# Attention softmax: the maximum's subtraction moved into the exponential's bias

### What is the reference?

```python
B, S, _ = hs.shape            # 16, 100, 512
Q = (hs @ q_w + q_b).reshape(B, S, H, HD).transpose(0, 2, 1, 3)
K = (hs @ k_w + k_b).reshape(B, S, H, KPH).transpose(0, 2, 1, 3)
V = (hs @ v_w + v_b).reshape(B, S, H, KPH).transpose(0, 2, 1, 3)
scores = jnp.einsum('bhsk,bhtk->bhst', Q[..., :KPH], K) / math.sqrt(KPH)
attn = jax.nn.softmax(scores, axis=-1)
ao = jnp.einsum('bhst,bhtv->bhsv', attn, V)
...
mla_out = ao @ o_w + o_b
probs = jax.nn.softmax(mla_out @ router_w + router_b, axis=-1)
topw, topi = jax.lax.top_k(probs, TOPK)
```

### Which lines change?

VectorE's reduction writes the negated maximum, and its subtraction goes. ScalarE takes the exponential of each head by itself (eight instructions of 100 columns for a half in place of one of 800), straight from the score banks in PSUM, with the head's negated maximum as the bias. The factor 1/4 of the scores moves from the exponential into the q bias-add on VectorE. What waited for the subtraction to have read the score banks now waits for the exponential.

```diff
@@ -228,7 +228,7 @@
         V = [place(f"V{i}", [S, H, KPH + 1]) for i in range(2)]
         att = [place(f"att{i}", [S, HB, S]) for i in range(2)]
         attT = [place(f"attT{i}", [S, HB, S]) for i in range(2)]
-        smax = [place(f"smax{i}", [S, HB]) for i in range(2)]
+        nsmax = [place(f"nsmax{i}", [S, HB]) for i in range(2)]
         den = place("den", [S, H])
         ao = place("ao", [S, H, KPH])
         aoT = place("aoT", [P, NB, S])
@@ -371,7 +371,6 @@
         v_sb = sem("v_sb")
         sc_ps = sem("sc_ps")
         smax_done = sem("smax_done")
-        sub_done = sem("sub_done")
         att_exp = sem("att_exp")
         attT_ps = sem("attT_ps")
         attT_sb = sem("attT_sb")
@@ -827,9 +826,14 @@
                     .then_inc(attT_sb, 1)
 
             def exponentials(t, u):
-                act.wait_ge(sub_done, 2 * t + u + 1)
-                act.activation(att[u][:, :, :], att[u][:, :, :], ACT.Exp, scale=float(KPH) ** -0.5) \
-                    .then_inc(att_exp, 1)
+                act.wait_ge(smax_done, 2 * t + u + 1)
+
+                if not (isinstance(t, int) and t == 0):
+                    act.wait_ge(attT_ps, 2 * t - 1 + u)
+                for h in range(HB):
+                    ins = act.activation(att[u][:, h, :], bank[2 * u + h // 4][0:S, (h % 4) * S:(h % 4 + 1) * S], ACT.Exp,
+                                         bias=nsmax[u][:, h:h + 1])
+                ins.then_inc(att_exp, 1)
 
             def hsT_to_sbuf(b):
                 act.wait_ge(hsT_ps, b + 1)
@@ -1094,7 +1098,7 @@
                 if do.cur:
 
                     if do.prev:
-                        pe.wait_ge(sub_done, 2 * t)
+                        pe.wait_ge(att_exp, 2 * t)
                     for c in range(KC):
                         m = nc.tensor.matmul(bank[2][0:S, 0:LAT], hsT[:, c, :], wv[:, c, :], start=(c == 0),
                                              stop=(c == KC - 1))
@@ -1144,7 +1148,7 @@
                     pe.wait_ge(chosen_done, t - 1)
                     pe.wait_ge(lg_sb, t - 1)
                     if do.cur:
-                        pe.wait_ge(sub_done, 2 * t + 1)
+                        pe.wait_ge(att_exp, 2 * t + 1)
                     nc.tensor.matmul(rank_bank[:, 0:E], before[0:S, 0:S], chosen[:, :], start=True, stop=True)
                     nc.tensor.matmul(rank_bank[:, E:2 * E], ones[0:S, 0:S], chosen[:, :], start=True, stop=True) \
                         .then_inc(rank_ps, 1)
@@ -1423,18 +1427,11 @@
 
                 view = [bank[2 * u + i][0:S, 0:4 * S].rearrange("s (h n) -> s h n", h=4) for i in range(2)]
                 dve.wait_ge(sc_ps, 2 * t + u + 1)
+                if not (isinstance(t, int) and t == 0):
+                    dve.wait_ge(att_exp, 2 * t - 1 + u)
                 for i in range(2):
-                    ins = dve.tensor_reduce(smax[u][:, 4 * i:4 * i + 4], view[i], axis=AX.X, op=ALU.max)
+                    ins = dve.tensor_reduce(nsmax[u][:, 4 * i:4 * i + 4], view[i], axis=AX.X, op=ALU.max, negate=True)
                 ins.then_inc(smax_done, 1)
-                dve.wait_ge(smax_done, 2 * t + u + 1)
-
-                if not (isinstance(t, int) and t == 0):
-                    dve.wait_ge(attT_ps, 2 * t - 1 + u)
-                for i in range(2):
-                    ins = dve.tensor_tensor(att[u][:, 4 * i:4 * i + 4, :], view[i],
-                                            smax[u][:, 4 * i:4 * i + 4].rearrange("s (h o) -> s h o", o=1)
-                                            .to_broadcast([S, 4, S]), ALU.subtract)
-                ins.then_inc(sub_done, 1)
 
             def attend(t, p, do):
                 if do.route:
@@ -1452,8 +1449,8 @@
                 if do.cur:
                     dve.wait_ge(qk_ps, t + 1)
                     for g in range(NB):
-                        ins = dve.tensor_scalar(qT[:, g, :], bank[4][:, g * S:(g + 1) * S], qbT[:, g:g + 1], None,
-                                                ALU.add)
+                        ins = dve.tensor_scalar(qT[:, g, :], bank[4][:, g * S:(g + 1) * S], qbT[:, g:g + 1],
+                                                float(KPH) ** -0.5, ALU.add, ALU.mult)
                     ins.then_inc(q_sb, 1)
                     for g in range(NB):
 
```

### What does the profiler show before the change?

The page is one execution under the profiler, slowest core; times in us unless marked ns, Lnnn a source line. Parts: engine busy times, 40 slices in busy tenths (PEclk is TensorE's granted clock), DMA queues, the critical chain, the costliest instruction groups (busy, mean ns, idle before and its releaser), DMA issues.

```text
span 1221.6 us, 21010 instructions
## 1 busy us (share of the span) xinstructions
PE 1102.6 (90%) x6788; PEld 903.8 (74%) x6788; DVE 887.0 (73%) x2068; ACT 548.3 (45%) x1068; POOL 262.2 (21%) x219
## 2 busy tenths in 40 slices
PE   3599999986999989999999938999999999999993
PEld 3466666654666667777887728999998998998993
DVE  3555555536999977878877738887888888888881
ACT  1244444335666613333323316564565565556550
POOL 1160000004666620222222220111111111111111
PEclk9899999997999999999999958999999999999997
DMA  7542233218992000000012448878868868778854
GB/s 205 143 149 97 97 97 97 97 49 267 382 382 81 0 12 9 24 25 27 27 27 55 117 132 268 248 215 245 261 199 253 252 205 262 230 227 244 241 144 124
DMA packets 124079, 189.77 MB, mean 155 GB/s; under 512 B 35032, under 2 KB 36284, under 8 KB 123976
## 3 DMA queue, kind: packets, MB, share of 16 engines
q1 hardware_dynamic: 113544, 170.09, 42.0%
q0 software_dynamic: 10496, 19.18, 8.2%
HBM read 137.02 MB, written 55.49 MB: 158 GB/s over the span
## 4 chain that ended last, share of the span: by engine, by line
PE 65%; DVE 14%; SPq 5%; DMA 5%; issue 5%; ACT 3%; POOL 1%; DVEq 1%; ACTq 0%; POOLq 0%
PE bank L998 7%; PE bank L1191 6%; PE bank L1192 6%; PE bank L1193 6%; PE bank L1207 6%; PE bank L1209 6%; PE bank L1208 6%; PE bank L1083 4%; DMA ctx<-in_ctx_dram 4%; PE bank L1157 3%; DVE Wel L1393 3%; PE bank L1099 2%; PE bank L1060 2%; SPq L473 2%; PE bank L1051 2%
## 5 line engine op out<-in xcount | busy, mean ns | idle before, releaser
L1191 PE MATMUL bank<-mTh,w1l 128*128 128x256 f32 x640 | 181.8, 284 | 4.7 <-DVE w1l L1599 4.7
L1192 PE MATMUL bank<-mTl,w1h 128*128 128x256 f32 x640 | 181.8, 284 | 0.0
L1193 PE MATMUL bank<-mTh,w1h 128*128 128x256 f32 x640 | 181.7, 284 | 0.0
L709 POOL DMA_INDIRECT total<-y_t,row_i x40 | 66.4, 1659 | 418.8 <-DVE y_t L1626 402.2
L682 POOL TENSOR_TENSOR We<-We,W_hc 128x512 f32<-128x512 f32 x64 | 100.1, 1594 | 243.3 <-ACT We L795 243.3
L900 ACT ACTIVATE w2h<-raw 128x512 fp32r<-128x512 f32 x160 | 99.6, 623 | 109.8 <-PE bank L1209 108.1
L1191 PEld LDWEIGHTS bank<-mTh,w1l 128*128 128x128 f32 x640 | 123.6, 193 | 5.8 <-issue 5.1
L1207 PE MATMUL bank<-w2h,h1l 128*128 128x512 f32 x320 | 126.4, 395 | 0.0
L1209 PE MATMUL bank<-w2h,h1h 128*128 128x512 f32 x320 | 124.7, 390 | 0.0
L1208 PE MATMUL bank<-w2l,h1h 128*128 128x512 f32 x320 | 124.5, 389 | 0.0
L1192 PEld LDWEIGHTS bank<-mTl,w1h 128*128 128x128 f32 x640 | 123.5, 193 | 0.7
(11 more groups left out here) (207 smaller groups left out, 2355.5 us busy)
## 6 DMA issues: line engine op xcount, KB each, us to landing
raw<-in_L_ffn_w_dram SPq DMA_DIRECT2D x40, 1024.0 KB, 8.1
raw<-in_L_ffn_w_dram SPq DMA_DIRECT2D x20, 2048.0 KB, 9.2
lists<-zeros SPq DMA_DIRECT2D x12, 2560.0 KB, 21.6
ctx<-in_ctx_dram SPq DMA_DIRECT2D x16, 768.0 KB
xs<-lists SPq DMA_DIRECT2D x20, 512.0 KB, 8.2
ctx<-in_ctx_dram SPq DMA_DIRECT2D x16, 512.0 KB
b_t<-in_L_ffn_b_dram SPq DMA_DIRECT2D x20, 256.0 KB, 8.1
x_all<-in_x_dram SPq DMA_DIRECT2D x4, 800.0 KB
```

Of the source, the lines that this page charges most:

```text
L1191: nc.tensor.matmul(bank[f % 2][:, 0:TR], wl, mTh[p][:, c, :], start=(c == 0), stop=False)
L1192: nc.tensor.matmul(bank[f % 2][:, 0:TR], wh, mTl[p][:, c, :], start=False, stop=False)
L1193: m = nc.tensor.matmul(bank[f % 2][:, 0:TR], wh, mTh[p][:, c, :], start=False, stop=(c == KC - 1))
```

### How fast was the old version?

| | |
|---|---|
| time before, median of 3 runs | 1226.27 us (1225.3 to 1227.27) |
| time of the profiled execution | 1223.26 us |
| its span | 1221.6 us |
| TensorE products busy | 1102.6 us, 90% |
| TensorE weight loads busy | 903.8 us, 74% |
| VectorE busy | 887.0 us, 73% |
| ScalarE busy | 548.3 us, 45% |
| GpSimd busy | 262.2 us, 21% |
| chain that ended last | PE 65%, DVE 14%, SPq 5%, DMA 5%, issue 5%, ACT 3% |

### What was expected?

TensorE's queue was taken to set the attention stage's pace: at most 0.35 us a step, 5.2 us in all, less what ScalarE's added exponentials give back, leaves about 3.5 us and 1222.8 us, range 1219.8 to 1228.5.

### Did it help?

Run time stayed within half a per cent, down by 0.35%.

The kernel after takes 1221.76 us (median of 8 runs, 1220.08 to 1224.5) against 1225.76 us for the kernel before (8 runs, 1223.88 to 1228.81). The medians differ by 4.0 us. The ratio is 0.9965, with a 95% interval of 0.9953 to 0.9977, which is a gain of 2.8 to 5.8 us: about a third of a per cent, and clear of noise. The profiled execution took 1220.83 us.

A forecast was written before the change was run, and what follows sets the result against it.

The forecast's parts named there:

- TensorE waits for the division, and the subtraction keeps the division back: Attention step: head-output transposes wait for VectorE's division, ending at 576.77 behind two reductions and two subtractions; without subtractions near 575.95.
- At most 0.35 us a step: Attention steps: transposes follow the scores with no wait, saving at most 0.35 us in each of 15 steps, 5.2 us.
- Eight exponentials take 2.2 us, and give back 0.05 to 0.15 us: ScalarE, first half: eight exponentials of 0.35 us, 0.09 us hidden between neighbours, take 2.2 us and end near 577.25.
- The copy of the head outputs is what the o_w product waits for: ScalarE copies head outputs after the first half's exponentials; copy ends near 577.6, o_w product starts near 577.7, not 577.95.
- 0.2 to 0.3 us a step, 3.5 us in all: Attention loop steps: expected net gain of 0.2 to 0.3 us a step, about 3.5 us in all.
- The second half's exponentials cost nothing: ScalarE: the second half's exponentials fall under the next step's projections and cost nothing.
- Loss of 0.4 us a step if the biased exponentials do not overlap: Rival: exponentials end near 577.85, o_w product starts at 578.35, fifteen steps lose 0.4 us each: 1232 us; slower given 0.19.
- the term that it had: Attention loop steps: the forecast's gain of 0.2 to 0.3 us a step, about 3.5 us in all.

### Why was the prediction right, and where it was not?

The prediction was 1222.8 us, 3.5 us less than the 1226.27 us that were known. Measured were 1221.76 against 1225.76 us, 4.0 us less (2.8 to 5.8); the forecast of 3.5 lies within that. The main cause of the gain is the one that it named, though by the traces it gives only about half: the division of the head outputs no longer stands behind VectorE's subtraction, which takes 0.16 us off each loop step (16.29 to 16.13 us) and 2.2 us off 14 steps. The other half, 2.8 to 2.9 us in the traces, came from TensorE's clock in the drain of the stage, the stretch from the last o_w product that has scores beside it to the load of the first expert rows, and was not foreseen.

- *TensorE waits for the division, and the subtraction keeps the division back.* Right. With the subtraction kept, and only the division put ahead of it and the copy of the head outputs put ahead of the exponential, a step fell from 16.29 to 15.91 us, though VectorE did all of its work. What counts most is the order, and not VectorE's saved work.
- *At most 0.35 us a step.* Too low. With the subtraction gone and only two short unbiased exponentials per half, the step took 15.77 us, 0.52 us less. The forecast counted the wait ahead of the transposes alone. But once they need not wait, the first weight load also slips under the running score products: the transposes of the head outputs then start 0.17 us ahead of those of the next rows, where they started 0.32 us ahead in the kernel before.
- *Eight exponentials take 2.2 us, and give back 0.05 to 0.15 us.* The duration was near, what they give back was not. Eight last 1.98 us, 361 ns each and a start every 0.23 us. What they give back is 0.36 us of the 0.52, since the step with two unbiased exponentials takes 15.77 us and the step with eight biased ones takes 16.13.
- *The copy of the head outputs is what the o_w product waits for.* The step that failed. In one step of the kernel after, the copy ends at 561.74, but the exponentials also release the rank products of the router, which write the PSUM bank that the scores lie in. These start only at 561.62, after the exponentials' end at 561.51, and take 0.35 us; the o_w product stands behind them at 562.00. The forecast read the wait on the o_w product, and passed over the same wait on the two products ahead of it. An estimate of the shares: with eight exponentials put into the kernel before, the o_w product starts 0.05 us after the copy's end. So here the copy alone would have let it start at about 561.79, 2.36 us after the last score product's start, against 2.22 us with two unbiased exponentials: 0.14 us given back, as forecast; the rank products take the other 0.21 us.
- *0.2 to 0.3 us a step, 3.5 us in all.* Mis-sized: 0.16 us a step, about 2.5 us with the first step. The forecast held its o_w product, at 577.7 by the timeline, against 577.95 by the chain, where a product starts only when the one ahead of it ends. The timeline has that product at 577.83, so like against like the forecast's own terms give 0.13 us, or 2 us in all. That this lies near 0.16 is in part luck: eight exponentials were set 0.2 us too long and the rank products at nothing, and the two nearly cancel. The o_w product was to start 2.64 us after the last score product's start, and started 2.57 us after it.
- *The second half's exponentials cost nothing.* Right: they end at 564.10, and ScalarE then waits 3.77 us for the next step's transposes.
- *Loss of 0.4 us a step if the biased exponentials do not overlap.* They do overlap. But at this place in the step ScalarE has no room for more: with eight exponentials put into the kernel before and the subtraction left where it was, the step grew to 17.22 us and the kernel took 1244.47 us, 19 us more. The exponentials pay for themselves only because they start 1.0 us earlier (0.1 us after the last score product's start, where it was 1.1 us), straight from PSUM.

What the forecast left out altogether is the drain. It went from 31.65 to 28.71 us; second executions of both kernels gave 31.50 and 28.73. The granted clock was 1.00 through the steps and fell to 0.50 (1.2 GHz) 7.0 us into the drain before and 9.6 us into it after. Between the drain's start and the fall TensorE was busy for most of the time: 5.55 of the first 6.6 us before, and 7.59 of the first 9.3 us after. So after, the 32 products of the mix ran at the full clock (2.77 us in place of 4.10), and later products partly so; the products on the chain behind the first o_w product are 2.9 us shorter in sum, which is all of the difference. It repeats from one execution to the next, and it does not need the subtraction gone: the kernel that keeps it and divides first has 28.78 us as well. In the three traces in which TensorE waits in each step for a division behind the subtraction the drain took 31.5 to 32.0 us, and in the four in which it does not 28.7 to 30.3 us. So the drain's gain goes with the earlier division; how the steps move the clock's fall stays open.

Steps and drain together make 5.2 us, and 5.4 with the first step (15.77 to 15.51 us), where the medians differ by 4.0 us (2.8 to 5.8) and the two profiled spans by 2.5 us. In these two the kernel after lost the rest in stages that the change does not touch: it reached its first row transposes 1.8 us later (438.57 us against 436.82), and took 1.2 us longer from the load of the first expert rows to the end. These stages vary without the change: in the seven traces, of which one is from another chip, the first row transposes start between 436.4 and 442.4 us, with the same work ahead of them. So the forecast sum was close for a reason that was half luck: the term that it had was 1 us too large, and a term of nearly 3 us was missing.

### What carries over to other kernels?

Where an engine works in a fixed order, look first at what stands ahead of the instruction that the bottleneck waits for: moving the division ahead of the subtraction, and the copy of its result ahead of the exponential, shortened the step by 0.38 us, more than the change that also took VectorE's subtraction away and gave ScalarE seven more instructions in each half. When a wait moves to a later event, list every instruction that carries it, and take the first in the queue: here two small rank products, and not the o_w product behind them. Look also at the tail of a stage: here TensorE's clock fell in it, the change in the steps went with a later fall, and that term (2.9 us) was larger than the one that was aimed at (2.5 us).

### What did the runs show of the hardware?

A biased exponential of 100 columns took 361 ns on average from PSUM and 366 ns from SBUF, where the same engine's plain copy of 200 columns took 337 ns. The Trainium skill, page "ScalarE: Activation LUTs", section "What ACT_TABLE_LOAD costs", puts an activation with a pointer as its bias at about 280 ns and 0.833 ns a column, which gives an estimate of 363 ns here; the traces agree.

Neighbouring exponentials overlap by different amounts. Eight from SBUF took 2.26 us, a start every 271 ns, so that 95 ns are hidden; eight from PSUM took 1.98 us, a start every 231 ns, so that 130 ns are hidden. The same page and section of the Trainium skill gives about 93 ns for back-to-back activations: the run from SBUF agrees with it, and the run from PSUM hides more. The source alone does not explain it: two exponentials of 400 columns from PSUM without a bias took 0.90 us, 501 ns each, so that about 100 ns are hidden. The two runs of eight also differ in their bias, one column of zeros for all against a new column for each head; which of these counts was not run apart.
